# Feed-forward stages of a macaron block: a new order of vector, scalar and GpSimd work over a pair of tiles, and one split of h's scales for both tiles

### Which function is being tuned?

```python
def fp4_quant_dequant(x):          # blocks of 16, grid 0, .5, 1, 1.5, 2, 3, 4, 6
    xb = x.reshape(shape[:-1] + (shape[-1] // BLOCK, BLOCK))
    scale = jnp.max(jnp.abs(xb), axis=-1, keepdims=True) / 6.0
    scale = jnp.maximum(scale, jnp.float32(1e-12))
    xn = xb / scale
    idx = jnp.searchsorted(_MID, jnp.abs(xn))
    q = _GRID[idx] * jnp.sign(xn) * scale
...
    gate = fp4_linear(x, w_gate)
    y = fp4_linear(x, w_up)
    h = jax.nn.silu(gate) * y
    return fp4_linear(h, w_down)
...
    x = x + 0.5 * _L0_ffn_ref(_layernorm(x, axis=-1), L0_ffn_w_gate, L0_ffn_w_up, L0_ffn_w_down)
    x = x + _L0_attn_ref(_layernorm(x, axis=-1), L0_attn_Wq, L0_attn_Wk, L0_attn_Wv)
    x = x + 0.5 * _L0_ffn_ref(_layernorm(x, axis=-1), L0_ffn_w_gate, L0_ffn_w_up, L0_ffn_w_down)
```

### Which lines change?

VectorE, ScalarE and GpSimd get one schedule for a pair of tiles in place of the same schedule for each tile. The seven steps that bring the scales of h to range and split them (`dve_h_max` to `dve_h_sl`) run once for both tiles, 88 columns wide in place of 44, with one buffer in place of two; the multiplication of codes by scales (`dve_h_q`) of a pair's second tile moves into the next pair. The scale of x, `dve_x_s`, once for a pair before and after, moves from behind `dve_h_max` to behind `dve_h_sd`. ScalarE makes the factor of the residual (`act_h_fc`) once for a pair. The orders of TensorE and SyncE stay.

```diff
@@ -152,17 +152,12 @@
         hn = [carve(F, i16) for _ in range(2)]
         hc = [carve(F, f16) for _ in range(2)]
         hq = [carve(2 * F, f16) for _ in range(2)]
-        ham = [carve(HB) for _ in range(2)]
-        hs = [carve(HB) for _ in range(2)]
-        hri = [carve(HB) for _ in range(2)]
-        hsp = [carve(HB) for _ in range(2)]
-        hsd = [carve(HB) for _ in range(2)]
-        hsp2 = [carve(2 * HB, f16) for _ in range(2)]
-        hsh, hsl = ([v[:, pl * HB:(pl + 1) * HB] for v in hsp2] for pl in range(2))
-        hmx = [carve(1) for _ in range(2)]
-        hpw = [carve(1) for _ in range(2)]
-        hin = [carve(1) for _ in range(2)]
-        hfc = [carve(1) for _ in range(4)]
+        ham2, hs2, hri2, hsp, hsd = (carve(2 * HB) for _ in range(5))
+        ham, hs, hri = ([v[:, u * HB:(u + 1) * HB] for u in range(2)] for v in (ham2, hs2, hri2))
+        hsp2 = carve(4 * HB, f16)
+        hsh, hsl = hsp2[:, 0:2 * HB], hsp2[:, 2 * HB:4 * HB]
+        hmx, hpw, hin = (carve(2) for _ in range(3))
+        hfc = [carve(2) for _ in range(2)]
         assert at[0] <= pT_late
...
@@ -583,13 +592,16 @@
 
         def pool_pair(gp, odd, x3=True, x4=True, z1=False):
             pool_h_y(2 * gp, 0)
+            if x4:
+                pool_x_var(gp + 4, odd)
             if z1:
                 pool_z_lo(1)
             pool_h_y(2 * gp + 1, 1)
             if x3:
                 pool_x_y(gp + 3)
             if x4:
-                pool_x_rstd(gp + 4, odd)
+                pool_x_root(gp + 4)
+                pool_x_shift(gp + 4, odd)
@@ -720,9 +732,11 @@
                 nc.scalar.wait_ge(h_q, n - 1)
             nc.scalar.activation(hc[u], hn[u], ACT.Copy, scale=0.25 * CODE, bias=0.125 * CODE).then_inc(h_c, 1)
 
-        def act_h_fc(n, u, w):
-            nc.scalar.wait_ge(h_pw, n + 1)
-            nc.scalar.activation(hfc[w], hpw[u], ACT.Identity, scale=cst[:, C_D:C_D + 1]).then_inc(h_fc, 1)
+        def act_h_fc(gp, odd):
+            nc.scalar.wait_ge(h_pw, gp + 1)
+            if not isinstance(gp, int) or gp >= 2:
+                nc.scalar.wait_ge(res, 2 * gp - 2)
+            nc.scalar.activation(hfc[odd], hpw, ACT.Identity, scale=cst[:, C_D:C_D + 1]).then_inc(h_fc, 1)
 
         def act_x_c(q):
             nc.scalar.wait_ge(x_n, q + 1)
@@ -730,27 +744,29 @@
             nc.scalar.activation(xc, xn, ACT.Copy, scale=0.25 * CODE, bias=0.125 * CODE).then_inc(x_c, 1)
 
         def act_pair(gp, p, odd, start=None, x2=True, x3=True, x4=True, z1=False):
-            for u in range(2):
-                n, late = 2 * gp + u, start != 0 or u == 1
-                act_silu(n, u)
-                if u == 1 and z1:
-                    act_z_hi(1)
-                    act_load_table(ACT.Exp)
-                if u == 1 and x3:
-                    act_x_z(gp + 3, p + 3)
-                if late:
-                    act_h_n(n - 1, 1 - u)
-                if u == 0 and x2:
-                    act_x_n(gp + 2)
-                if u == 1 and x4:
-                    act_x_squares(gp + 4, p + 4, odd)
-                if late:
-                    act_h_c(n - 1, 1 - u)
-                    act_h_fc(n - 1, 1 - u, (2 * odd + u - 1) % 4)
-                if u == 0 and x2:
-                    act_x_c(gp + 2)
-                if u == 0 and x4:
-                    act_x_mean(gp + 4, p + 4, odd)
+            a = 2 * gp
+            act_silu(a, 0)
+            if start != 0:
+                act_h_n(a - 1, 1)
+            if x4:
+                act_x_mean(gp + 4, p + 4, odd)
+            if start != 0:
+                act_h_c(a - 1, 1)
+            if x4:
+                act_x_squares(gp + 4, p + 4, odd)
+            act_silu(a + 1, 1)
+            if z1:
+                act_z_hi(1)
+                act_load_table(ACT.Exp)
+            if x2:
+                act_x_n(gp + 2)
+                act_x_c(gp + 2)
+            if x3:
+                act_x_z(gp + 3, p + 3)
+            act_h_n(a, 0)
+            act_h_c(a, 0)
+            if start != 0:
+                act_h_fc(gp - 1, 1 - odd)
...
-        def dve_h_max(n, u):
-            V.wait_ge(h_s, n + 1)
-            V.tensor_reduce(hmx[u], hs[u], axis=AX.X, op=ALU.max).then_inc(h_mx, 1)
-
-        def dve_h_pow(n, u):
-            V.wait_ge(h_mx, n + 1)
-            V.tensor_scalar(hpw[u].bitcast(i32), hmx[u].bitcast(i32), EXP_BITS, None, ALU.bitwise_and
-                            ).then_inc(h_pw, 1)
-
-        def dve_h_inv(n, u):
-            V.wait_ge(h_pw, n + 1)
-            V.tensor_scalar(hin[u].bitcast(i32), hpw[u].bitcast(i32), -1, H_INV_BITS, ALU.mult, ALU.add
-                            ).then_inc(h_in, 1)
-
-        def dve_h_sp(n, u):
-            V.wait_ge(h_in, n + 1)
-            V.tensor_scalar(hsp[u], hs[u], hin[u], None, ALU.mult).then_inc(h_sp, 1)
-
-        def dve_h_sd(n, u):
-            V.wait_ge(h_sp, n + 1)
-            V.scalar_tensor_tensor(hsd[u], hsp[u], SPLIT9, hsp[u], ALU.mult, ALU.subtract).then_inc(h_sd, 1)
-
-        def dve_h_sh(n, u):
-            V.wait_ge(h_sd, n + 1)
-            V.scalar_tensor_tensor(hsh[u], hsp[u], SPLIT9, hsd[u], ALU.mult, ALU.subtract).then_inc(h_sh, 1)
-
-        def dve_h_sl(n, u):
-            V.wait_ge(h_sh, n + 1)
-            V.tensor_tensor(hsl[u], hsp[u], hsh[u], ALU.subtract).then_inc(h_sl, 1)
+        def of_two(v):
+
+            return v.rearrange("p (u b) -> p u b", u=2)
+
+        def dve_h_max(gp):
+            V.wait_ge(h_s, 2 * gp + 2)
+            V.tensor_reduce(hmx, of_two(hs2), axis=AX.X, op=ALU.max).then_inc(h_mx, 1)
+
+        def dve_h_pow(gp):
+            V.wait_ge(h_mx, gp + 1)
+            if not isinstance(gp, int) or gp >= 1:
+                V.wait_ge(h_fc, gp)
+            V.tensor_scalar(hpw.bitcast(i32), hmx.bitcast(i32), EXP_BITS, None, ALU.bitwise_and).then_inc(h_pw, 1)
+
+        def dve_h_inv(gp):
+            V.wait_ge(h_pw, gp + 1)
+            V.tensor_scalar(hin.bitcast(i32), hpw.bitcast(i32), -1, H_INV_BITS, ALU.mult, ALU.add).then_inc(h_in, 1)
+
+        def dve_h_sp(gp):
+            V.wait_ge(h_in, gp + 1)
+            V.tensor_tensor(of_two(hsp), of_two(hs2), hin.unsqueeze(2).to_broadcast([P, 2, HB]), ALU.mult
+                            ).then_inc(h_sp, 1)
+
+        def dve_h_sd(gp):
+            V.wait_ge(h_sp, gp + 1)
+            V.scalar_tensor_tensor(hsd, hsp, SPLIT9, hsp, ALU.mult, ALU.subtract).then_inc(h_sd, 1)
+
+        def dve_h_sh(gp):
+            V.wait_ge(h_sd, gp + 1)
+            V.scalar_tensor_tensor(hsh, hsp, SPLIT9, hsd, ALU.mult, ALU.subtract).then_inc(h_sh, 1)
+
+        def dve_h_sl(gp):
+            V.wait_ge(h_sh, gp + 1)
+            V.tensor_tensor(hsl, hsp, hsh, ALU.subtract).then_inc(h_sl, 1)
 
         def dve_h_g(n, u):
             V.wait_ge(h_c, n + 1)
             v = hc[u].bitcast(i16)
             V.tensor_scalar(v, v, ROUND_CODE, ROUND_CODE, ALU.add, ALU.subtract).then_inc(h_g, 1)
 
-        def dve_h_q(n, u, landed):
-
-            V.wait_ge(h_g, n + 1)
-            V.wait_ge(h_sl, n + 1)
-            if not isinstance(n, int) or n >= 2:
+        def dve_h_q(gp, u, landed):
+
+            V.wait_ge(h_g, gp * 2 + (u + 1))
+            V.wait_ge(h_sl, gp + 1)
+            if not isinstance(gp, int) or gp >= 1:
                 V.wait_ge(h_T[landed[1]], landed[0] * 16 + 16)
             V.tensor_tensor(hq[u].rearrange("p (l j b) -> p l j b", l=2, j=BL),
                             hc[u].rearrange("p (j b) -> p j b", j=BL).unsqueeze(1).to_broadcast([P, 2, BL, HB]),
-                            hsp2[u].rearrange("p (l b) -> p l b", l=2).unsqueeze(2).to_broadcast([P, 2, BL, HB]),
-                            ALU.mult).then_inc(h_q, 1)
-
-        def dve_res(n, w, tile):
-
-            V.wait_ge(d_mm, n + 1)
-            V.wait_ge(h_fc, n + 1)
+                            hsp2.rearrange("p (l u b) -> p l u b", l=2, u=2)[:, :, u].unsqueeze(2
+                            ).to_broadcast([P, 2, BL, HB]), ALU.mult).then_inc(h_q, 1)
+
+        def dve_res(gp, odd, u, tile):
+
+            V.wait_ge(d_mm, 2 * gp + u + 1)
+            V.wait_ge(h_fc, gp + 1)
             xs_ = x_sb[:, bass.ds(tile * D, D)]
-            V.scalar_tensor_tensor(xs_, ps_dn[w % 2], hfc[w], xs_, ALU.mult, ALU.add).then_inc(res, 1)
+            V.scalar_tensor_tensor(xs_, ps_dn[u], hfc[odd][:, u:u + 1], xs_, ALU.mult, ALU.add).then_inc(res, 1)
 
         def dve_last_add(i):
 
             dve_attention_add((B - 1) * TB + i, i, ((B - 1) * TB + i) * D)
 
-        def dve_pair(gp, qd, p, odd, start=None, x2=True, x3=True, end=False, adds=()):
-
-            for u in range(2):
-                n, v, w = 2 * gp + u, 1 - u, 2 * odd + u
-                k = None if start is None else 2 * start + u
-                early, late = u == 0 and x2, u == 1 and x3
-                more = not (end and u == 1)
-                dve_h_rin(n, u)
-                if late:
-                    dve_x_amax(gp + 3)
-                dve_h_max(n, u)
-                if late:
```

(104 more changed lines are left out.)

### What does the profiler show before the change?

How to read it: one execution, slowest core, us unless ns; L and a number is a source line. 1 busy time by engine, 2 the same in 40 slices (tenths; PEclk the granted TensorE clock), 3 DMA queues, 4 the chain that set the end, 5 groups by cost and what they waited for, 6 DMA issues and landing times.

```text
span 1303.4 us, 25349 instructions
## 1 busy us (share of the span) xinstructions
PE 1165.0 (89%) x7673; PEld 746.1 (57%) x7673; DVE 1054.2 (81%) x3257; ACT 786.9 (60%) x1663; POOL 568.9 (44%) x531
## 2 busy tenths in 40 slices
PE   2689998998998789989998999989999889889897
PEld 1255555555554556666675667556665555555555
DVE  6899999999999766547555655664899999999997
ACT  4667777667764345435533543565676776776763
POOL 2444444544544244434442453444354454444442
PEclk9899999999999999999999999999999999999999
DMA  6953443444444546655663665556254454544545
GB/s 213 228 103 72 84 86 73 88 81 79 83 80 73 105 93 118 99 114 96 110 122 79 117 97 121 91 97 113 55 105 102 104 107 96 107 103 96 112 100 126
DMA packets 462743, 134.41 MB, mean 103 GB/s; under 512 B 441296, under 2 KB 461904, under 8 KB 462672
## 3 DMA queue, kind: packets, MB, share of 16 engines
q1 hardware_dynamic: 454928, 125.62, 50.1%
q10 hardware_dynamic: 7744, 7.86, 1.9%
HBM read 11.34 MB, written 8.39 MB: 15 GB/s over the span
## 4 chain that ended last, share of the span: by engine, by line
DVE 34%; PE 26%; issue 23%; ACT 8%; POOL 6%; DMA 1%; SPq 1%; ACTq 1%; DVEq 1%; POOLq 0%
PE ps L1503 11%; PE ps L1491 8%; DVE arena L953 5%; DVE arena L1009 5%; DVE arena L957 4%; POOL arena L540 3%; PE ps L1456 3%; POOL arena L529 2%; PE ps L1476 2%; DVE arena L1113 2%; DVE arena L966 2%; ACT arena L669 2%; PE ps L1469 1%; ACT arena L781 1%; DVE arena L942 1%
## 5 line engine op out<-in xcount | busy, mean ns | idle before, releaser
L1456 PE MATMUL ps<-wguT,arena 128*128 128x512 f16 (+1 forms) x2304 | 480.3, 363 | 5.7 <-DMA arena<-arena 5.6
L1456 PEld LDWEIGHTS ps<-wguT,arena 128*128 128x128 f16 x2304 | 225.9, 98 | 227.0 <-issue 10.3
L540 POOL TENSOR_TENSOR arena<-arena 128x704 f32<-128x704 f32 x128 | 192.0, 1500 | 368.3 <-DVE arena L966 368.3
L1417 PE MATMUL ps<-wdT,arena 128*128 128x256 f16 x2176 | 263.0, 275 | 73.1 <-DMA arena<-arena 69.4
L1417 PEld LDWEIGHTS ps<-wdT,arena 128*128 128x128 f16 x2176 | 209.4, 99 | 128.8 <-issue 74.1
L567 POOL TENSOR_TENSOR arena<-arena 128x128 f16<-128x128 f32 (+7 forms) x64 | 143.9, 2249 | 236.4 <-ACT arena L781 197.1
L715 ACT ACTIVATE arena<-arena 128x704 int16<-128x704 f32 x128 | 100.9, 788 | 167.0 <-POOL arena L540 165.9
L790 ACT ACTIVATE arena<-ps,arena,cst 128x128 f16<-128x128 f32 (+7 forms) x64 | 80.5, 1258 | 193.8 <-DVE arena L1118 189.9
L1503 PE MATMUL ps<-arena 128*128 128x256 f16 x1632 | 188.8, 273 | 9.3 <-DVE x_sb L1129 9.3
L1491 PE MATMUL ps<-arena 128*128 128x512 f16 (+3 forms) x960 | 187.7, 348 | 3.5 <-ACT arena L781 3.5
L1503 PEld LDWEIGHTS ps<-arena 128*128 128x128 f16 x1632 | 158.0, 98 | 37.0 <-DVE x_sb L1129 9.1
(11 more groups left out here) (128 smaller groups left out, 1510.2 us busy)
## 6 DMA issues: line engine op xcount, KB each, us to landing
out_dram<-x_sb SPq DMA_DIRECT2D x32, 256.0 KB, 2.7
x_sb<-in_L_attn_x_dram ACTq DMA_DIRECT2D x3, 2048.0 KB, 8.7
arena<-arena SPq DMA_TRANSPOSE x384, 3.5
arena<-arena SPq DMA_DIRECT2D x8, 256.0 KB, 3.3
arena<-arena SPq DMA_DIRECT2D x4, 512.0 KB, 3.3
x_sb<-in_L_attn_x_dram ACTq DMA_DIRECT2D x1, 1536.0 KB, 7.3
arena<-in_L_ffn_w_down_dram SPq DMA_DIRECT2D x1, 704.0 KB, 8.8
arena<-in_L_ffn_w_gate_dram SPq DMA_DIRECT2D x1, 640.0 KB, 4.5
```

Of the source, the lines that this page charges most:

```text
L540: g.tensor_tensor(hy[u].rearrange("p (j b) -> p b j", j=BL), h[u].rearrange("p (b j) -> p b j", j=BL), hri[u].unsqueeze(2).to_broadcast([P ...
L1417: i = nc.tensor.matmul(ps_dn[w % 2], hT[w][:, c * P:(c + 1) * P], wdT[:, k, :], start=(s == 0), stop=(s == len(DOWN_STEPS) - 1))
L1456: i = nc.tensor.matmul(psf[:, 1536 * u + lo:1536 * u + hi], xv[:, u, xl, kt, :], wguT[:, wl, lo // P:hi // P, kt, :], start=(s == 0), stop ...
```

### How long did it take before?

| | before |
|---|---|
| time, median of 3 (lowest to highest), us | 1306.32 (1304.23 to 1306.85) |
| the profiled execution: time / span, us | 1305.19 / 1303.4 |
| granted TensorE clock, whole span | 0.991 of full speed |
| busy share of the span: PE / DVE / ACT / POOL | 89% / 81% / 60% / 44% |
| first feed-forward, 60 to 340 us: busy PE / DVE / ACT / POOL, us | 253.69 / 270.32 / 202.70 / 130.78 |
| attention, 340 to 980 us: the same | 596.36 / 434.21 / 333.18 / 275.96 |
| second feed-forward, 980 to 1300 us: the same | 289.91 / 304.56 / 218.76 / 142.98 |

### What happened to the run time?

Run time went down by 4.0%.

| | before | after |
|---|---|---|
| time, median of 4 (lowest to highest), us | 1305.28 (1303.37 to 1306.85) | 1252.96 (1250.53 to 1254.83) |
| ratio to before, 95% interval | 1 | 0.9602 (0.9585 to 0.9618) |
| span of the profiled execution, us | 1303.4 | 1252.2 |
| granted TensorE clock, whole span | 0.991 | 0.986 |
| a pair of tiles in the steady part of the first feed-forward, us | 12.11 | 10.85 |

The changed kernel is faster by 4.0%. The length of a pair is read from the starts of the scale of x (once for each pair), over 24 pairs: before from 96.0 to 386.6 us, after from 95.1 to 355.4 us.

The account below looks back on a forecast made before the run. VectorE was taken to bound the feed-forward; a pair falls from 12.2 to 11.2 us, with TensorE, VectorE and a loop nearly equal. 59 x 1.0 us off 1306, a few us given back: 1250 us, range 1225 to 1282 us.

Parts of the forecast that it names:

- VectorE as the limit before: Feed-forward stages: VectorE, busy about 96 us of every 100, is the limit, not TensorE; a pair is 12.2 us.
- 0.6 us (merged steps): VectorE, each pair: seven small instructions go, 0.10 to 0.12 us each, less about 0.2 us for doubled width.
- 0.85 us (blocked scale): VectorE, each pair: scale of x, 1.03 us beside GpSimd's multiplication, falls clear of it in its new place.
- The loop that the prediction did add up: Kernel after: reciprocal, GpSimd 1.5, ScalarE 4.2, VectorE from h to next pair's reciprocal 5.0, handovers 0.2: 10.9 us a pair.
- The prediction's 10.7 us: VectorE after the change: a pair comes to about 10.7 us, its present gaps included.
- TensorE at 10.9 us a pair: TensorE: a pair's matmuls back to back, gate and up 3.56 us a tile, down 1.86 us, about 10.9 us.
- the interaction of three nearly equal limits: TensorE, VectorE and the loop nearly equal after the change; a little added for interaction: 11.2 us a pair.
- what is given back: Ends of stages: a few us of the 59 us gain lost again, giving 1250 us.
- 59 pairs: Feed-forward: 64 pairs less some 5 at stage ends, 1.0 us off each, 59 us, all on the path.
- the strongest rival: Single order makes a longer loop: 1.3 us a pair cancels the gain, 0.3 us more gives 1325 us; slower 0.07.
- the three waits that the prediction named for its rival: Longer loop: ScalarE's pair factor holding up VectorE's power step, second tile's codes late, transposes landing behind TensorE.

### Why was the prediction right in its total, and what was wrong inside it?

The prediction was 1250 us, 1225 to 1282 us; the kernel took 1252.96 us.

**Main cause of the gain.** Before the change a pair of tiles took 12.11 us, and two limits stood close together. The first was a loop of one pair through three engines: reciprocal of x on VectorE, multiplication of x on GpSimd, cells of x on ScalarE with all that ScalarE does behind them up to the next silu, h on VectorE, and on to the next reciprocal, 12.09 us in the trace. The second, 0.4 us behind it, was VectorE itself: busy for 96.1 us of 100 (11.64 us a pair), with a scale of x that took 1.03 us because it was held until GpSimd's multiplication ended. The change eases both, and merges the split besides; a pair takes 10.85 us, which is TensorE's own time back to back (5.42 us a tile). With only the scale and the reciprocal of x moved behind the next h, the kernel before took 1316.83 us, since that made the loop longer. With only the cells of x moved behind ScalarE's other work it took 1285.33 us, 11.71 us a pair, with VectorE alone in the chain of waits. The two together, with nothing merged, gave 1263.24 us, 42 of the 52 us. From the other side, the changed kernel with ScalarE's order of before took 1360.93 us, and with the seven merged steps issued for each tile 1275.09 us.

So the loop had to be opened together with VectorE's saving: that is shown. How the 52 us divide between the new order and the merged split has no single answer: the new order without the merged split is worth 27 us (1275.09 beside 1302.54 us), and the merged split 22 us more on top of it, while two moves in the old order give 42 us without it. Each part alone meets the next limit. GpSimd's new order was not tried by itself.

**VectorE as the limit before: the step that failed.** The prediction said that VectorE, not TensorE, bounded the feed-forward, and counted 0.6 us (merged steps) and 0.85 us (blocked scale) as time off the path. The blocked scale did fall, from 1.03 to 0.17 us. But when only that was done, VectorE's busy time fell from 96.1 to 89.8 us of 100 and the pair grew by 0.26 us. A busy share of 96% was read as the limit, and the loop through the reciprocal and the cells of x, 12.09 us, was not looked for in the kernel before. The loop that the prediction did add up, 10.9 us for the kernel after, is another one: GpSimd's 1.5 us and ScalarE's cells, mean, codes, squares and silu are the steps behind the reciprocal of h. The merged steps were taken for too much as well: undoing them cost 0.36 us a pair, not 0.6 us.

**The blocked step.** The prediction had the scale of x fall clear of GpSimd's multiplication, and it does. It missed that the multiplication to range takes its place in the block: 1.05 us for 88 columns. Moved behind h it takes 0.24 us, and the time stays at 1250.67 us, so this miss cost nothing. The Trainium skill, page "SBUF — State Buffer", section "Who interferes with whom", says that VectorE and GpSimd share a pair of ports as an exclusive lock, and that a VectorE instruction with two on-chip inputs, or one such as `tensor_scalar` in a two-port mode, is blocked while a GpSimd instruction that reads on-chip memory and started first has the pair. By that rule the multiplication to range (two inputs) is held, and so is the scale of x if it runs in such a mode, which no trace shows directly. The traces agree with it: each of the two ends with GpSimd's multiplication (at 1153.15 us before, at 1107.45 us in the changed kernel), and outside it the scale takes 0.17 us and the multiplication 0.24 us.

**VectorE after.** The prediction's 10.7 us, with the present gaps in it, is close to the 10.84 us that VectorE is occupied; but the parts differ. With the multiplication to range moved out of the block VectorE needs 10.2 us; in the changed kernel the block fills the rest. So the sum of 10.7 us came near for a partly wrong reason.

**TensorE and the loops after.** TensorE at 10.9 us a pair was right (10.84 us). The loop over h's reciprocal, put at 10.9 us, comes to about 10.5 us in the trace: 0.5 us from the reciprocal's start to GpSimd's, 1.50 us on GpSimd, 4.18 us on ScalarE (4.2 us predicted), 4.1 us on VectorE from h to the reciprocal (5.0 us predicted), handovers 0.2 us; h starts some 0.3 us later than the silu would let it. The loop over x's reciprocal is open: the cells of x now come after the second silu, and GpSimd's multiplication of x ends at 1110.44 us where its cells start at 1111.64 us, 1.2 us later. The prediction added 0.3 us for the interaction of three nearly equal limits, 11.2 us in all; nothing was needed, the pair is 10.85 us and TensorE shows no idle time in the steady part. That the limits are nearly equal was right: TensorE and VectorE stand level. Seven small VectorE instructions more cost 0.36 us a pair, and VectorE's blocked step moved clear of the block gained nothing (1250.67 us).

**The number of pairs and what is given back.** The prediction took 1.0 us off each of 59 pairs and gave back a few. By the starts of the scale of x the gain is 1.25 us a pair over 52 pairs: 26 from 83.9 to 400.2 us before and from 84.2 to 368.5 us after (32.0 us), and 26 from 945.7 to 1260.7 us before and from 924.2 to 1206.0 us after (33.2 us), 65.2 us. Of that about 14 us come back: 4.0 us between the last scale of x of the first feed-forward and the third of the second one (400.18 to 881.65 us before, 368.52 to 853.96 us after), 6.1 us in the next three pairs of the second feed-forward (881.6 to 945.7 us before, 854.0 to 924.2 us after), 3.5 us behind the last pair, 0.3 us in the first pairs. The errors, too little for each pair, too many pairs and too little given back, cancel; that the total came within 3 us is luck in that part. Which part of the new order costs the time at the stage ends was not tried.

**The way to a slower kernel.** The prediction named a longer loop over ScalarE as the strongest rival, with 1325 us. It did not come in this kernel, but an order that makes a loop longer does cost that much: with ScalarE's order put back to that of before, the kernel took 1360.93 us, 12.91 us a pair. The loop was the one through x's reciprocal and cells. Of the three waits that the prediction named for its rival, late codes of the second tile did occur there (VectorE waited up to 1.3 us for them), but h had to wait on after them, for the silu.

### What carries over to other kernels?

Where several engines with fixed orders pass a tile around, measure the loop as well as the busy shares: take two starts of the same instruction one period apart and follow the releasers between them. An engine at 96% can stand beside a loop that is a little longer than its own work, and then time saved on it does not shorten the period until the loop is opened too (here 1317 us in place of a gain, as the move lengthened the loop). Change the orders of the engines as a set: the same new VectorE order gave 1253 us with its own ScalarE order and 1361 us with the old one.

### What was not expected of the hardware?

- A VectorE instruction of 0.17 to 0.24 us took up to 1.05 us when it started within GpSimd's 1.5 us multiplication, and ended with it. This was seen on a one-input `TENSOR_SCALAR` of 32 columns and on a two-input `TENSOR_TENSOR` of 88 columns. It counts as busy time: of a VectorE that looks full, 99.9 us of 100, 0.6 us a pair came free when that one instruction was moved, and none as long as it stood there.
- A short instruction is mostly fixed time: the subtraction of the split takes 198 ns for 44 columns and 236 ns for 88. Issuing a merged step a second time, outside the block, cost only 0.05 to 0.07 us from start to start.
